# A graph layer on one core: differences, remainders and the sum with x go from GpSimd to VectorE

### Which function is being tuned?

```python
xc = transpose(x, (0, 2, 1))                               # 128 x 1024
h = relu(bn1(conv1d(xc, conv1_w)))                         # one tap
h = bn2(conv1d(h, conv2_w, pad=8))                         # 17 taps
x_conv = relu(h + xc)
s = x @ w_se.T + b_se                                      # 1024 x 3
A = exp(-dist(s, s)) * adj                                 # 1024 x 1024
x_nmp = A @ relu(x @ w_msg.T + b_msg)
gi = concat(x_conv, x_nmp) @ w_ih.T + b_ih;  gh = x @ w_hh.T + b_hh
r, z = sigmoid(gi_r + gh_r), sigmoid(gi_z + gh_z)
n = tanh(gi_n + r * gh_n)
out = layernorm(x + (1 - z) * n + z * x)
```

### What was edited?

DVE takes over `differences`, `d_low` and, from PSUM and scaled, the sum of x with M2 (`add_x_and_m2`), which makes ACT's copy `copy_m2` and its tile fall away. On ACT `h_full` comes ahead of chunk 4's `a_high` in every batch, and waits for the last difference, not for its remainder; on DVE `pre_n` comes ahead of chunk 3's remainder. What stays on POOL begins after given masks.

```diff
@@ PE, conv2
                         if m == 3:
-                            pe.wait_ge(m2_set, b + 1)
+                            pe.wait_ge(x_m2_set, b + 1)
@@ ACT
             def h_full(n, prev, ps):
                 act.wait_ge(conv1_ready, n + 1)
                 if prev:
-                    act.wait_ge(d_lo_set[0], n)
+                    act.wait_ge(d_f_set[0], n)
...
-            def copy_m2(n):
-                act.wait_ge(m2_ready, n + 1)
-                act.activation(m2_f[:], ps_c[:, T:2 * T], ACT.Identity,
-                               scale=dv[:, SC2:SC2 + 1]).then_inc(m2_set, 1)
...
-                    if c == 4 and first:
-                        h_full(b + 1, True, ps_m)
                     if c == 4 and not first:
                         act_n(b - 1)
+                    if c == 4 and not last:
+                        h_full(b + 1, True, ps_m)
...
                     if c == 3 and not first:
                         d_high(b, 0, True)
-                        copy_m2(b)
-                    if c == 4 and not first and not last:
-                        h_full(b + 1, True, ps_m)
@@ DVE
+            def differences(n, d):
+                dve.wait_ge({2: h_f_set, 1: d_lo_set[2], 0: d_lo_set[1]}[d], n + 1)
+                a, z, op = ((0, 2, ALU.subtract), (1, 2, ALU.add), (2, 1, ALU.subtract))[d]
+                at = [h_f[:, k:k + 2 * DW].rearrange("p (t q) -> p q t", q=2) for k in (a, z)]
+                dve.tensor_tensor(d_f[:], at[0], at[1], op).then_inc(d_f_set[d], 1)
+
+            def d_low(n, d):
+                dve.wait_ge(d_hi_set[d], n + 1)
+                dve.tensor_tensor(d_lo[d][:], d_f[:], d_hi[d][:].bitcast(F32),
+                                   ALU.subtract).then_inc(d_lo_set[d], 1)
+
+            def add_x_and_m2(n, p):
+                dve.wait_ge(m2_ready, n + 1)
+                x = x_f[p][:].rearrange("p (t q) -> p q t", q=2)
+                for q, scale in enumerate((SC2, NSC2)):
+                    ins = dve.scalar_tensor_tensor(out=ab[:, q, :], in0=ps_c[:, T:2 * T], scalar=dv[:, scale:scale + 1],
+                                                   in1=x[:, q, :], op0=ALU.mult, op1=ALU.add)
+                ins.then_inc(x_m2_set, 1)
...
             def batch(b, p, first, last):
+                if first:
+                    differences(b, 1)
                 for c in range(NC):
                     mask(b, c)
...
+                    if c == 1 and first:
+                        differences(b, 0)
                     if c == 2 and not first:
                         reset_n(b - 1)
+                        d_low(b, 1)
+                        differences(b, 0)
+                    if c == 2 and first:
+                        d_low(b, 0)
+                        add_x_and_m2(b, p)
+                    if c == 3 and not first:
+                        pre_n(b - 1)
+                        add_x_and_m2(b, p)
+                    if c == 4 and not first:
+                        d_low(b, 0)
+                    if c == 5 and not last:
+                        messages_and_s(b + 1, True, not first)
...
                     a_low(b, c)
-                    if c == 0 and not first:
-                        c_even_low(b - 1)
+                    if c == 0:
+                        if first:
+                            d_low(b, 1)
+                        else:
+                            c_even_low(b - 1)
+                            differences(b, 1)
                     if c == 3 and not first:
-                        pre_n(b - 1)
                         blend_x(b - 1)
...
                     if c == 5 and not last:
                         score_rows(b + 1)
+                        differences(b + 1, 2)
...
-                    if c == 7 and not first and not last:
-                        norm_apply(b - 1, 0)
+                    if c == 7 and not last:
+                        d_low(b + 1, 2)
+                        if not first:
+                            norm_apply(b - 1, 0)
...
+            differences(0, 2)
             sum_taps()
+            d_low(0, 2)
@@ POOL (differences, d_low and add_x fall away)
             def batch(b, p, first, last):
-                differences(b, 1)
-                d_low(b, 1)
-                differences(b, 0)
-                if not first and not last:
-                    x_low(b + 1, 1 - p)
-                d_low(b, 0)
                 if first:
                     x_low(b + 1, 1 - p)
...
-                add_x(b, p)
-                if not last:
-                    differences(b + 1, 2)
-                if not first:
-                    blend(b - 1)
-                if not last:
-                    d_low(b + 1, 2)
...
+                else:
+                    if not last:
+                        pool.wait_ge(masked, b * NC + 4)
+                        x_low(b + 1, 1 - p)
+                        pool.wait_ge(masked, b * NC + 6)
+                    blend(b - 1)
+                    if not last:
+                        norm_scale(b - 1)
+                if not last:
+                    pool.wait_ge(masked, (b + 1) * NC + 1)
                 c_odd_low(b)
```

More of the change, by code:

```diff
@@ L61 @@
 (G1, B1, M1, V1, G2, B2, M2, V2, BI_R, BI_Z, BI_N, BH_R, BH_Z, BH_N) = range(14)
-(SC1, SH1, SC2, SH2, HB_R, HB_Z, HB_N) = range(7)
+(SC1, SH1, SC2, SH2, HB_R, HB_Z, HB_N, NSC2) = range(8)
 def build(nc, xT, adjT, w_c1, w_msg, w_se, w_hh, w_ih, w_c2, vec, b_msg, b_se, out):
@@ L88, in build @@
         vecs = sb("vecs", [P, 14])
-        dv = sb("dv", [P, 7])
+        dv = sb("dv", [P, 8])
         bmsg = sb("bmsg", [P, P])
@@ L108, in build @@
         a_lo = [sb(f"a_lo{p}", [P, N], F32R) for p in range(2)]
-        m2_f = sb("m2_f", [P, T])
         ab = sb("ab", [P, 2, T])
@@ L190, in build @@
         exp_done = sem("exp_done"); a_hi_set = sem("a_hi_set"); x_hi_set = sem("x_hi_set")
-        h_f_set = sem("h_f_set"); m2_set = sem("m2_set"); msg_hi_set = sem("msg_hi_set")
+        h_f_set = sem("h_f_set"); msg_hi_set = sem("msg_hi_set")
         c_f_set = sem("c_f_set"); c_hi_set = sem("c_hi_set"); n_hi_set = sem("n_hi_set")
@@ L871, in batch @@
                         add_m0_or_m3(b, 1)
-                    if c == 5 and not last:
-                        messages_and_s(b + 1, True, not first)
                     a_low(b, c)
-                    if c == 0 and not first:
-                        c_even_low(b - 1)
+                    if c == 0:
[4 more added lines that the diff above has]
+                            differences(b, 1)
                     if c == 3 and not first:
-                        pre_n(b - 1)
                         blend_x(b - 1)
@@ L961, in _ @@
             dve.tensor_scalar(dv[:, HB_R:HB_Z + 1], dv[:, HB_R:HB_Z + 1], 0.5, None, ALU.mult)
+            dve.tensor_scalar(dv[:, NSC2:NSC2 + 1], dv[:, SC2:SC2 + 1], -1.0, None, ALU.mult)
             dve.tensor_scalar(dv[:, HB_N:HB_N + 1], vecs[:, BH_N:BH_N + 1], 0.5, None,
                               ALU.mult).then_inc(dv_set, 1)
+            differences(0, 2)
             sum_taps()
+            d_low(0, 2)
             messages_and_s(0, False, False, s_only=True)
@@ L1029, in x_low @@
                                    ALU.subtract).then_inc(x_lo_set, 1)
[L1031 to L1042, removed]
             def c_odd_low(n):
@@ L1047, in c_odd_low @@
                                    ALU.subtract).then_inc(c_lo_set[1], 1)
[L1049 to L1054, removed]
             def blend(g):
@@ L1060, in batch @@
             def batch(b, p, first, last):
-                differences(b, 1)
-                d_low(b, 1)
-                differences(b, 0)
-                if not first and not last:
-                    x_low(b + 1, 1 - p)
-                d_low(b, 0)
                 if first:
                     x_low(b + 1, 1 - p)
-                if first:
                     pool.wait_ge(w_g0_hi_set, 1)
@@ L1083, in batch @@
                                        w_hi[:, W_HH:W_C2].bitcast(F32), ALU.subtract).then_inc(w_gates_lo_set, 1)
-                if not first and not last:
-                    norm_scale(b - 1)
+                else:
[8 more added lines that the diff above has]
+                    pool.wait_ge(masked, (b + 1) * NC + 1)
                 c_odd_low(b)
@@ L1088, in batch @@
                     norm_scale(b - 1)
-            pool.wait_ge(pads_set, 1)
-            differences(0, 2)
-            d_low(0, 2)
             runs(pool, batch)
```

### What does the profiler show before the change?

How to read it: one execution, slowest core, us unless ns; L and a number is a source line. 1 busy time by engine, 2 the same in 40 slices (tenths; PEclk the granted TensorE clock), 3 DMA queues, 4 the chain that set the end, 5 groups by cost and what they waited for, 6 DMA issues and landing times. The chain is left out here.

```text
span 476.6 us, 5646 instructions
## 1 busy us (share of the span) xinstructions
PE 424.9 (89%) x1854; PEld 344.8 (72%) x1854; DVE 387.0 (81%) x528; ACT 273.8 (57%) x327; POOL 250.1 (52%) x114
## 2 busy tenths in 40 slices
PE   7297759989999799998999799998999899999890
PEld 7175648867888688877888688877888688886760
DVE  6966995779868897788878797788977798788766
ACT  2355447644685449654684647664486547853461
POOL 2446543578246945469337764469346682455022
PEclk9589989997999889997999979997999979999996
DMA  7243315212262124412261213522162122521011
GB/s 258 79 142 96 102 62 175 88 49 85 89 222 72 62 88 136 165 52 88 83 206 63 88 53 121 179 88 74 58 218 90 57 75 88 178 88 46 0 44 44
DMA packets 21422, 48.23 MB, mean 101 GB/s; under 512 B 2080, under 2 KB 11040, under 8 KB 21280
## 3 DMA queue, kind: packets, MB, share of 16 engines
q1 hardware_dynamic: 21408, 48.05, 31.0%
HBM read 43.85 MB, written 4.19 MB: 101 GB/s over the span
## 5 line engine op out<-in xcount | busy, mean ns | idle before, releaser
L526 ACT CAST a_hi<-a_f 128x1024 fp32r<-128x1024 f32 x64 | 67.1, 1049 | 125.7 <-DVE a_f L696 125.7
L696 DVE TENSOR_TENSOR a_f<-a_f,adj_ring 128x1024 f32<-128x1024 f32 x64 | 118.9, 1858 | 24.2 <-ACT a_f L520 24.0
L701 DVE TENSOR_TENSOR a_lo<-a_f,a_hi 128x1024 fp32r<-128x1024 f32 x64 | 83.3, 1301 | 47.5 <-ACT a_hi L526 47.3
L1041 POOL TENSOR_TENSOR d_lo<-d_f,d_hi 128x1038 fp32r<-128x1038 f32 x24 | 66.0, 2752 | 89.1 <-ACT d_hi L545 89.1
L520 ACT ACTIVATE a_f<-ps_s 128x1024 f32<-128x1024 f32 x64 | 65.3, 1020 | 35.5 <-PE ps_s L301 35.5
L345 PE MATMUL ps_c<-d_hi,w_hi 128*128 128x512 f32 x184 | 76.6, 417 | 2.0 <-DVE w_lo L930 1.4
L345 PE MATMUL ps_c<-d_lo,w_hi 128*128 128x512 f32 x184 | 77.9, 423 | 0.0
L345 PE MATMUL ps_c<-d_hi,w_lo 128*128 128x512 f32 x184 | 76.9, 418 | 0.0
L1037 POOL TENSOR_TENSOR d_f<-h_f 128x1038 f32<-128x1038 f32 x24 | 66.5, 2770 | 10.4 <-ACT h_f L538 9.7
L1022 POOL TENSOR_TENSOR rstd<-rstd,neg_half 128x8 f32<-128x8 f32 (+1 forms) x9 | 19.5, 2172 | 56.7 <-DVE rstd L850 56.7
L314 PE MATMUL ps_n<-a_hi,msg_hi 128*128 128x512 f32 x128 | 42.8, 417 | 5.3 <-DVE a_lo L701 5.3
(11 more groups left out here) (200 smaller groups left out, 851.9 us busy)
## 6 DMA issues: line engine op xcount, KB each, us to landing
adj_ring<-adjT_in SPq DMA_DIRECT2D x64, 512.0 KB, 3.3
x_f<-xT_in SPq DMA_DIRECT2D x8, 512.0 KB, 4.1
x_gate<-xT_in SPq DMA_DIRECT2D x8, 512.0 KB, 4.9
out<-gates SPq DMA_DIRECT2D x16, 256.0 KB, 2.8
gates<-w_c_in SPq DMA_DIRECT2D x1, 1088.0 KB, 5.8
gates<-w_ih_in SPq DMA_DIRECT2D x2, 192.0 KB, 7.1
gates<-w_hh_in SPq DMA_DIRECT2D x1, 192.0 KB, 7.3
gates<-w_c_in SPq DMA_DIRECT2D x1, 64.0 KB, 2.9
```

The lines of the kernel that those rows point to most:

```text
L526: act.copy(a_hi[c % 2][:], a_f[c % 2][:]).then_inc(a_hi_set, 1)
L696: dve.tensor_tensor(a_f[c % 2][:], a_f[c % 2][:], adj_ring[:, c % SLOTS, :], ALU.mult).then_inc(masked, 1)
L701: dve.tensor_tensor(a_lo[c % 2][:], a_f[c % 2][:], a_hi[c % 2][:].bitcast(F32), ALU.subtract).then_inc(a_lo_set, 1)
L1041: pool.tensor_tensor(d_lo[d][:], d_f[:], d_hi[d][:].bitcast(F32), ALU.subtract).then_inc(d_lo_set[d], 1)
```

### How fast was the old version?

| | |
|---|---|
| median of 3 runs | 479.92 us (478.7 to 480.55) |
| profiled execution | 478.4 us, span 476.6 us |
| busy: PE, PE weight load | 424.9 us (89%), 344.8 us (72%) |
| busy: DVE, ACT, POOL | 387.0 us (81%), 273.8 us (57%), 250.1 us (52%) |
| mean granted PE clock | 0.93 of full |
| DMA | 48.23 MB, mean 101 GB/s |
| `h_full` in the steady batches | 7 times, first start 47.7 us, last 380.5 us |

### What was predicted before the run?

It took TensorE, with short stalls, to bound the kernel; plus 1.8 us a batch made about plus 12 us over six to seven batches, less some 3 us in the first: 489 us. It predicted 488 us, 80% range 462 to 506.

### Faster or slower?

Slower: a run takes 0.51% more time than it did.

The kernel takes 481.88 us (median of 20 runs, 478.53 to 490.93) where the kernel before takes 478.70 us beside it (20 runs, 478.38 to 480.56). The ratio is 1.0051, with a 95% interval of 1.0031 to 1.0071: half a per cent slower. It compares means and leaves out three slow runs of the kernel after, of 486.8 to 490.9 us. The profiled execution took 481.87 us, its span is 480.1 us.

The account below looks back on a forecast made before the run.

Parts of the forecast that it names:

- DVE's total hardly moves: On DVE, moved passes add some 9 us a batch, and masks no longer delayed by POOL give as much back.
- The wait for the opening remainder: At a batch's end, TensorE stalls 2.5 us because the next convolution's remainder follows the eighth adjacency remainder on DVE.
- The message product that the forecast had starting right on its operand: After the next batch's convolution begins: starts at 294.18 us before the change, would come some 2.8 us later.
- The wait in the middle of a batch: Mid-batch, the convolution's third part stalls 1.5 us, its remainder standing behind other DVE passes.
- The two waits of 2.4 us that go: In each batch, TensorE's waits of 1.5 us for the eviction and 0.9 us for the bank-freeing add both go.
- minus 2.4, plus 2.7, plus 1.5: Sum per batch: two waits gone, opening remainder's delay and mid-batch stall added, giving plus 1.8 us.
- the rest of the sum, minus 0.9: Per batch, the sum without the opening wait: minus 2.4 for waits gone, plus 1.5 for the mid-batch stall.
- The way to the other side, a clock that stays up and 460 us: TensorE's clock stays up without the eviction's stall, remainder's stall at most a microsecond: about 460 us; faster by over 0.5%: 0.27.
- The first batch: In the first batch, POOL splits weights unhindered, which gains some 3 us.

### Why the forecast had the sign right and the size wrong

The main cause of the outcome: DVE now delivers the remainder that opens the next batch's convolution behind the last adjacency remainder of a batch, and TensorE stands 3.5 us for it where it carries the loop itself. With that one pass moved ahead of chunk 6's mask and nothing else changed, the kernel took 470.2 us, 1.9% less than before the change, instead of 481.9 us. What the change otherwise gained is of the same size as this wait and the falls of the clock behind it, so the two nearly cancel. The sign is in part luck: the steady batches without a fall of the clock did not change (54.70 and 54.61 us), and the runs of the new kernel with the highest mean clock (0.964 or above) took 478.5 to 480.5 us, as long as the kernel before (478.4 to 480.6). In the profiled execution the start gained 5.0 us; the three batches and the end in which the clock fell behind a wait of TensorE lost 8.6 us, and the sum has no term for such falls.

- **DVE's total hardly moves: right.** It fell from 387.0 to 376.3 us. The 48 passes cost 1.24 us each, as read from a remainder pass, and with the sums 70.5 us came to DVE. The reason given was too small: the masks gave back 0.6 us each, 38.5 us in all, and by the forecast's own figures it was 0.64 us in eight masks, 5 us a batch, against 9. The rest came from passes that it did not look at, among them a 32-column pass of the score rows that fell from 2.32 to 0.18 us, 17 us in all.
- **The wait for the opening remainder: right, and mis-sized in its worth.** Forecast 2.5 us, put into the sum as 2.7; measured 3.5 us. When the pass was moved and 0.7 us of the wait was left, a steady batch became 1.0 us shorter (the stretch up to the add went from 21.3 to 20.1 us, the next grew by 0.2); in a batch where the clock falls behind the wait it costs some 1.5 us more. The message product that the forecast had starting right on its operand stood behind the convolution's passes without a wait of its own.
- **The wait in the middle of a batch: forecast 1.5 us, measured 1.23 us, worth nothing.** Taking it away, by running that remainder earlier, made the kernel 5.7 us slower: the pass then stood in front of a mask on DVE, where it cost 1.1 us a batch, and not beside a wait for ScalarE, and TensorE waited 1.22 us later in the batch instead.
- **The two waits of 2.4 us that go: they went, with other worths.** In the new order the eviction stands where DVE carries the loop. With both remainders run earlier, the old place of the eviction made TensorE wait 1.39 us again and the clock fall, and the kernel took 475.8 us as against 475.9. What the 1.5 us were worth in the old kernel was not measured alone, nor were the add's 0.9 us: with the eviction and the add alone moved in the old kernel, the stretch ahead of the add fell from 22.6 to 20.1 us, of which about 1.1 us is a remainder that now counts behind the add, and the kernel took 491.7 us; with the add put back in the new kernel it took 498.4 us. In both a GpSimd pass held up a remainder on DVE.
- **The forecast's failing step is its sum, "minus 2.4, plus 2.7, plus 1.5" a batch**, which adds TensorE's waits as if each lay on the path. Measured per steady batch: minus 1.3 us up to the add, plus 1.0 us from the add to mask 6, plus 0.2 us after it, so no change, where plus 1.8 us was forecast. Of its terms the opening wait, plus 2.7, was worth about 1.0 us and the middle one, plus 1.5, nothing. That the rest of the sum, minus 0.9, comes close to the 1.0 us that a steady batch gained once the opening remainder was moved is luck: with nothing for the plus 1.5, about minus 1.0 is left for the minus 2.4.
- **The way to the other side, a clock that stays up and 460 us: half of it happened.** The clock no longer fell at the eviction (from the add to mask 6 the granted clock went from 0.82 to 1.00), and that stretch did not become shorter, since DVE carries it: with both remainders run earlier, 0.84 and 1.00 gave 21.1 us there alike.
- **The first batch: forecast 3 us of gain, measured 3.3 us in it and 1.7 us ahead of it.** GpSimd had split its weights by 47.2 us instead of 64.7; how much of the gain is due to that was not separated. **The end: not forecast**, 3.5 us lost; 2.9 us of them were gone with the opening remainder earlier.

The spread of the new kernel's runs goes with the clock: six at a mean granted clock of 0.964 or above took 478.5 to 480.5 us, ten at 0.954 to 0.957 481.1 to 483.8 us, four at 0.940 to 0.950 485.5 to 490.9 us. With the opening remainder earlier all four runs stood at 0.969 or 0.970 and within 0.5 us of each other. In the kernel before it goes the other way: 16 runs at 0.931 or below took 478.2 to 479.6 us, eight at 0.938 to 0.949 479.0 to 480.6 us; so the mean clock alone tells no time.

Not settled: why the clock fell behind the opening wait in two of five steady batches of the new kernel, after waits of 3.5 us, and in all of two variants of it, after waits of 3.0 to 3.6 us; and how the loss from the add to mask 6 divides between added passes, relieved contention and the 2.05 us in which DVE waits there for ScalarE. Moving the ScalarE pass behind the exponential made that stretch and the next 1.2 us shorter together.

### What carries over to other kernels?

Cut a loop over several engines at the handovers of its chain of waits, and price a wait only in a stretch that the waiting engine carries; the same microsecond of TensorE was worth a part or nothing here. When a pass goes to another engine, put it where that engine already waits (one remainder beside a wait for ScalarE cost nothing, one pass earlier it cost 1.1 us a batch), and not last before a consumer that carries the loop. Moving work earlier also moves what it releases: two reorderings alone made the old kernel 2.6% slower, because a GpSimd pass then began just ahead of a DVE pass and held it up by 1.74 us a batch.

### What did the hardware show?

- GpSimd delays only some DVE passes. A DVE remainder, with both inputs in SBUF, that began 1.0 us behind a GpSimd pass took 2.48 us instead of 1.23 in the new kernel with the add put back; in the new kernel the add, which reads PSUM, took 1.23 us with a GpSimd pass of 2.4 us running beside its start. Of two that began together, the one ahead kept its time: in the old kernel a DVE blend 0.01 us ahead of a GpSimd difference took 1.22 us and the difference 2.99, in six batches alike; with the two orders changed, the difference was 0.04 us ahead of a DVE remainder in every batch and took 1.92 us, the remainder 2.96. The Trainium skill, "GPSIMD Engine Reference", section Specifications, says that GpSimd shares its SBUF interfaces with VectorE and contends with VectorE instructions that have two SBUF inputs; the traces agree.
- With the eviction at its old place and both remainders earlier, the granted clock fell after a wait of 1.4 us of TensorE in front of 132-column products, in all six batches; in the new kernel it did not fall after four of the seven opening waits, of 3.5 us each, in front of 512-column products. While it was down in the first of these, 512-column products started every 0.43 us instead of 0.23 us. The Trainium skill, "TensorE: Matmul & The Clock Gate", section Part 1, gives two levels, 1.2 and 2.4 GHz; the starts agree with them: 512 columns in 0.43 us match the lower, in 0.23 us they come a little short of the higher.
